# The first pair's v in another PSUM bank, its bias added in the copy by VectorE, and new orders of work

## What was changed

v of the first pair is written to PSUM bank 5 (v of the other pairs stays in bank 0), and the scores of graphs 0 and 1 no longer wait for the copy of v. VectorE makes the copy of v for all four pairs and adds bv in it, from a tile that a transfer of 128 KB fills with bv in every row. The product with Wo and the sum with bo are gone, and x0 gets bo itself. The lists of all engines and the order of the loads are new.

```diff
 LOADS = (
-    "x0T0 wq0 wk0 wq1 wk1 wv bv cols x0T1 b1l adj0 w2 wo w1l x0T3 b1h rows adjT x0T2 x0_0 adj wv2 wqk2 x0_2 w1 bv2",
+    "x0T0 wq0 wq1 wk0 cols wk1 w2 adj0 wv adj x0T1 adjT bv w1l rows wo b1l wqk2 x0_0 x0T2 wv2 b1h x0T3 x0_2 bv2 w1",
 )
 ORDER: first line of "P", start of "A" and of "V"
-        "qk@0 v@0 scores@0 bW scores@1 bvo bWT qk@2 probsT0@0 probsT1@0 M@0 v@2 ctx@0 wa scores@2 o@0 gram probsT1@1 probsT0@1 bias2 sT@0",
+        "qk@0 scores@0 bW scores@1 v@0 bWT qk@2 probsT0@0 probsT1@0 M@0 v@2 wa ctx@0 scores@2 o@0 gram probsT0@1 probsT1@1 bias2 scores@3",
-        "x0_high@0 wv_high qk@0 x0_high@2 v@0 wo_high exp1@0 bWc exp0@0 exp1@1 bW exp0@1 probsT0@0 probsT1@0 qk@2 v@2 ctx_high@0 w1l_high",
+        "x0_high@0 qk@0 wv_high exp0@0 bWc x0_high@2 exp1@0 bW exp1@1 qk@2 probsT0@0 probsT1@0 wo_high exp0@1 ctx_high@0 w1l_high x0_high@4",
-        "wqk@0 x0_low wqk@1 wqk@2 wqk@3 qbias mask1@0 mask0@0 rsum1@0 mask1@1 mask0@1 rsum0@0 bo HT@0 wa w2c rsum0@1 rsum1@1 sumadj",
+        "wqk@0 x0_low wqk@1 wqk@2 qbias wqk@3 mask0@0 mask1@0 sumadj mask1@1 rsum0@0 mask0@1 rsum1@0 v@0 HT@0 wa w2c v@2 rsum1@1 rsum0@1",
...
-        bv_col, bo_rows = sb("bv_col", [128, KD]), sb("bo_rows", [128, DIM])
+        bv_rows = sb("bv_rows", [128, DIM])
...
+        def b_v(g):
+            return bank(0 if g else 5, 2, DIM)
...
-                "bv": (bv_col[:, :], bias[:, BV].rearrange("o (c p) -> (o p) c", p=128)),
+                "bv": (bv_rows[:, :], bias[:, BV].to_broadcast([128, DIM])),
...
             def x0b_pair(g):
-                pool.wait_ge(signal("bo_rows"), 1)
+                pool.wait_ge(signal("loaded_rows"), 16)
-                nc.gpsimd.tensor_tensor(x0[:, g:g + 2], x0[:, g:g + 2], bo_rows[:, :].unsqueeze(1).to_broadcast([128, 2, DIM]),
+                nc.gpsimd.tensor_tensor(x0[:, g:g + 2], x0[:, g:g + 2], row("bo").unsqueeze(1).to_broadcast([128, 2, DIM]),
...
             def v_pair(g):    # TensorE
-                    last = split_terms(bank(0, 2, DIM)[:, j], lambda l, c: x0s[:, g % 4 + j, l, c, :], lambda r, c: wvo_s[:, r, 0, c, :], KD)
+                    last = split_terms(b_v(g)[:, j], lambda l, c: x0s[:, g % 4 + j, l, c, :], lambda r, c: wvo_s[:, r, 0, c, :], KD)
             def scores(g):
-                pe.wait_ge(signal("v"), 2 * (g // 2) + 2)
+                if g > 1:
+                    pe.wait_ge(signal("v"), 2 * (g // 2) + 2)
...
-            def bvo(_):
...
-                for c in range(KD):
-                    last = nc.tensor.matmul(b_l1(0)[:, 0:DIM], bv_col[:, c:c + 1].to_broadcast([128, 128]), wvo_raw[:, 1, c, :], start=(c == 0), stop=(c == KD - 1))
             def wa(_):
-                pe.wait_ge(signal("bo_rows"), 1)
+                pe.wait_ge(signal("v"), 2)
...
-            def v_pair(g):    # ScalarE
-                act.wait_ge(signal("v_written"), g // 2 + 1)
-                if g > 2:
-                    act.wait_ge(signal("ctx_written"), g - 2)
-                nc.scalar.activation(v[:, g % 4:g % 4 + 2], bank(0, 2, DIM), ACT.Copy).then_inc(signal("v"), 2)
...
-            def bo_sum(_):    # VectorE
-                dve.wait_ge(signal("bvo_written"), 1)
-                dve.wait_ge(signal("loaded_rows"), 16)
-                nc.vector.tensor_tensor(bo_rows[:, :], b_l1(0)[:, 0:DIM], row("bo"), ALU.add).then_inc(signal("bo_rows"), 1)
...
+            def v_pair(g):    # VectorE
+                dve.wait_ge(signal("v_written"), g // 2 + 1)
+                dve.wait_ge(signal("loaded_bv"), 16)
+                if g > 2:
+                    dve.wait_ge(signal("ctx_written"), g - 2)
+                nc.vector.tensor_tensor(v[:, g % 4:g % 4 + 2], b_v(g), bv_rows[:, :].unsqueeze(1).to_broadcast([128, 2, DIM]), ALU.add).then_inc(signal("v"), 2)
```

More of the change, by code:

```diff
@@ L266, in _ @@
                 "b1h": (b1_raw[HIGH_ROW:HIGH_ROW + 1, :], bias[:, B1]), "b1l": (b1_raw[LOW_ROW:LOW_ROW + 1, :], bias[:, B1]),
-                "bv": (bv_col[:, :], bias[:, BV].rearrange("o (c p) -> (o p) c", p=128)), "bv2": (bv2_rows[:, :], bias[:, BV2].to_broadcast([128, DIM])),
+                "bv": (bv_rows[:, :], bias[:, BV].to_broadcast([128, DIM])), "bv2": (bv2_rows[:, :], bias[:, BV2].to_broadcast([128, DIM])),
             }
@@ L270, in _ @@
                 dst, src = transfers[name]
-                sp.dma_start(dst, src, allow_slow_non_contiguous=(name == "bv")).then_inc(signal("loaded_" + name), 16)
+                sp.dma_start(dst, src).then_inc(signal("loaded_" + name), 16)
             for g in range(GRAPHS):
@@ L630, in y3 @@
                 nc.tensor.matmul(ps[:, 2 + g % 2, 0:DIM], M[:, g, :], z3[:, g % 2, :], start=True, stop=True).then_inc(signal("y3"), 1)
-            def bvo(_):
-                pe.wait_ge(signal("loaded_wo"), 16)
-                pe.wait_ge(signal("loaded_bv"), 16)
-                for c in range(KD):
-                    last = nc.tensor.matmul(b_l1(0)[:, 0:DIM], bv_col[:, c:c + 1].to_broadcast([128, 128]), wvo_raw[:, 1, c, :], start=(c == 0), stop=(c == KD - 1))
-                last.then_inc(signal("bvo_written"), 1)
             def wa(_):
                 pe.wait_ge(signal("wa_col"), KD)
-                pe.wait_ge(signal("bo_rows"), 1)
+                pe.wait_ge(signal("v"), 2)
                 for c in range(KD):
@@ L711, in _ @@
                       "ctx": context, "o": projection, "sT": sT, "y1": y1, "z": y1W, "x2T": x2_transposed, "u": u_of, "v2": v2_of,
-                      "s2": scores2, "y2": y2, "mx": mx, "h": h_of, "hT": h_transposed, "hW": hW, "y3": y3, "wa": wa, "bvo": bvo, "gram": gram_of, "bias2": bias2, "bW": bW, "bWT": bWT_rows,
+                      "s2": scores2, "y2": y2, "mx": mx, "h": h_of, "hT": h_transposed, "hW": hW, "y3": y3, "wa": wa, "gram": gram_of, "bias2": bias2, "bW": bW, "bWT": bWT_rows,
                       "M": M_of, "Dinv": Dinv}
@@ L904, in _ @@
                       "w1_high": w1_high, "w2_high": w2_high, "b1": b1_parts, "wa": wa, "gram": gram_copy, "bias2": bias2, "bWc": bW_columns, "bW": bW,
-                      "M": M_copy, "qk": qk, "v": v_pair, "u": u_copy,
+                      "M": M_copy, "qk": qk, "u": u_copy,
                       "v2": v2_copy,
@@ L1200, in x4_norm @@
                 norm_apply("4", g, x4[:, g % 2], x4[:, g % 2]).then_inc(signal("normed4"), 1)
-            stages = {"wqk": wqk_parts, "x0_low": x0_first_low, "qbias": qbias, "bo": bo_sum, "wa": wa, "wa_sum": wa_total, "bias2_low": bias2_low, "b1_low": b1_low, "w2c": w2_centred,
+            stages = {"wqk": wqk_parts, "x0_low": x0_first_low, "qbias": qbias, "wa": wa, "wa_sum": wa_total, "bias2_low": bias2_low, "b1_low": b1_low, "w2c": w2_centred,
                       "sumadj": sumadj, "HT": HT_trio, "Dinv": Dinv_trio, "M": M_trio,
                       "mask0": lambda g: mask_half(g, 0), "mask1": lambda g: mask_half(g, 1),
-                      "rsum0": lambda g: rsum_half(g, 0), "rsum1": lambda g: rsum_half(g, 1), "ctx_low": ctx_low, "res1": res1,
+                      "rsum0": lambda g: rsum_half(g, 0), "rsum1": lambda g: rsum_half(g, 1), "v": v_pair, "ctx_low": ctx_low, "res1": res1,
                       "stats1": stats1, "x1": x1_norm, "t1": t1_of, "y1_low": y1_low, "a1T": a1T_of, "den": den_of, "rden1": rden1_of, "res2": res2,
```

## The computation

```python
x = _layernorm(x + _L0(x, adj))    # attention, 8 heads; scores * (adj + adj)
x = _layernorm(x + _L1(x, adj))    # A = exp(leaky(8*tanh((s_i+s_j)/8))) * adj; A @ x @ w
x = _layernorm(x + _L2(x, adj))    # adj * exp(q k^T), row-normalised, times v
x = _layernorm(x + _L3(x, adj))    # two hypergraph convolutions, 256 -> 512 -> 256

def _L0(x, adj):
    q, k, v = x @ Wq.T + bq, x @ Wk.T + bk, x @ Wv.T + bv
    attn = softmax((q @ k.T) * SCALE * (adj + adj))    # for each head
    return (attn @ v) @ Wo.T + bo
```

## Baseline

| what | value |
|---|---|
| time, median of 3 (lowest, highest) | 141.51 us (140.38, 141.53) |
| the profiled execution: its own time / span of its slowest core | 140.41 us / 138.6 us |
| spans of the 8 cores | 137.2 to 138.6 us |
| busy in the span: PE, DVE, ACT, POOL | 128.4, 110.2, 90.0, 91.8 us |
| instructions: PE, DVE, ACT, POOL | 1118, 476, 302, 178 |
| chain that ended last | PE 41%, POOL 30%, issue 13%, DMA 7% |
| input and output | 6.83 MB read, 1.05 MB written |

### One profiled run, no edit

The page is one execution under the profiler, slowest core; times in us unless marked ns, Lnnn a source line. Parts: engine busy times, 40 slices in busy tenths (PEclk is TensorE's granted clock), DMA queues, the critical chain, the costliest instruction groups (busy, mean ns, idle before and its releaser), DMA issues.

```text
span 138.6 us, 3892 instructions; the slowest of 8 cores (137.2 to 138.6 us)
## 1 busy us (share of the span) xinstructions
PE 128.4 (93%) x1118; PEld 116.9 (84%) x1118; DVE 110.2 (80%) x476; ACT 90.0 (65%) x302; POOL 91.8 (66%) x178
## 2 busy tenths in 40 slices
PE   5995799999999999999999999999999999999840
PEld 5994689989899989999889979899989998887820
DVE  0450639979989999978999989999798698998971
ACT  4136379899899999998889967544734371614200
POOL 4012183293896999998979995858976388445741
PEclk9999869999999999999999999999999999999996
DMA  3998999960000000000000000000000101100112
GB/s 60 217 95 235 293 252 230 348 254 1 0 5 0 2 2 0 7 0 7 0 0 5 0 2 0 2 5 0 2 2 5 38 0 38 43 12 25 40 38 76
DMA packets 5400, 8.12 MB, mean 59 GB/s; under 512 B 898, under 2 KB 3458, under 8 KB 5380
## 3 DMA queue, kind: packets, MB, share of 16 engines
q1 hardware_dynamic: 5380, 7.88, 21.6%
HBM read 6.83 MB, written 1.05 MB: 57 GB/s over the span
## 4 chain that ended last, share of the span: by engine, by line
PE 41%; POOL 30%; issue 13%; DMA 7%; SPq 3%; DVE 1%; POOLq 1%; DVEq 0%
PE ps L446 17%; DMA w_raw<-w_dram 7%; POOL probs L340 7%; POOL rstd L357 5%; POOL w_s L295 3%; SPq L271 3%; POOL vareps L349 3%; POOL x2s L295 3%; PE ps L680 2%; PE ps L503 2%; PE ps L563 2%; PE ps L492 2%; POOL x2b L398 2%; PE ps L597 2%; PE ps L630 2%
## 5 line engine op out<-in xcount | busy, mean ns | idle before, releaser
L821 ACT ACTIVATE probs<-probs,neg_max 128x128 f32<-128x128 f32 x64 | 24.8, 396 | 0.8 <-DVE neg_max L1041 0.8
L340 POOL TENSOR_TENSOR probs<-probs,rsum 128x512 f32<-128x512 f32 x16 | 16.8, 1059 | 8.0 <-DVE rsum L1048 8.0
L1036 DVE CUSTOM_DVE_ANT_0 probs<-ps,adj_s 128x128 f32<-128x128 f32 x64 | 14.7, 286 | 6.5 <-PE ps L492 6.5
L357 POOL TENSOR_TENSOR rstd<-vareps,minus_half 128x1 f32<-128x1 f32 x32 | 18.0, 564 | 1.9
L349 POOL TENSOR_TENSOR vareps<-mv,eps 128x1 f32<-128x1 f32 x32 | 7.2, 226 | 12.9 <-DVE mv L1020 12.6
L1025 DVE TENSOR_SCALAR x<-x,mv,rstd 128x256 f32<-128x256 f32 x32 | 13.3, 421 | 3.0 <-POOL rstd L357 2.9
L1014 DVE BATCH_NORM_STATS2 stats<-x 128x6 f32<-128x256 f32 x32 | 13.5, 421 | 0.3
L446 PE MATMUL ps<-w_s,hs 128*128 128x256 f32 x96 | 13.0, 285 | 0.0
L446 PE MATMUL ps<-w_s,mxs 128*128 128x512 f32 x48 | 12.5, 395 | 0.0
L821 ACT ACTIVATION_READ_ACCUMULATOR probs<-probs,neg_max 128x1 f32 x64 | 12.4, 194 | 0.0
L446 PE MATMUL ps<-x0s,wqk_s 128*128 128x256 f32 x96 | 12.4, 285 | 0.0
(11 more groups left out here) (162 smaller groups left out, 367.5 us busy)
## 6 DMA issues: line engine op xcount, KB each, us to landing
x0T<-xT_dram SPq DMA_DIRECT2D x4, 256.0 KB, 8.5
w_raw<-w_dram SPq DMA_DIRECT2D x2, 512.0 KB, 12.4
out_dram<-x SPq DMA_DIRECT2D x8, 128.0 KB, 1.9
x<-x_dram SPq DMA_DIRECT2D x1, 768.0 KB, 14.6
wqk_raw<-wqk_dram SPq DMA_DIRECT2D x4, 128.0 KB, 4.2
wvo_raw<-wvo_dram SPq DMA_DIRECT2D x2, 256.0 KB, 7.8
adjT_s<-adjT_dram SPq DMA_DIRECT2D x1, 512.0 KB, 10.4
wqk_raw<-wqk_dram SPq DMA_DIRECT2D x1, 512.0 KB, 13.5
```

The lines of the kernel that those rows point to most:

```text
L340: nc.gpsimd.tensor_tensor(probs[:, r, s], probs[:, r, s], rsum[:, r, s].to_broadcast([128, 4, N]), ALU.mult).then_inc(signal(f"probs{half} ...
L357: power = nc.gpsimd.tensor_tensor(rstd[n][:, r:r + 1], vareps[n][:, r:r + 1], minus_half[:, :], ALU.pow)
L821: last = nc.scalar.activation(probs[:, r, slot, :], probs[:, r, slot, :], ACT.Exp, bias=neg_max[:, r, slot:slot + 1], accum_out=row_sum[:, ...
L1036: last = nc.vector.tensor_tensor_reduce(probs[:, r, slot, :], ps[:, slot // 2, N * (slot % 2):N * (slot % 2) + N], adj_s[:, g], 1.0, LOWES ...
```

## A guess before measuring

It took the opening to be bound by a serial path through v, not engine throughput: 3.5 - 1.6 + 1.1 = 3.0 us earlier, about a quarter eaten, so 2.3 us less: 139.2 us against 141.51, range 136.8 to 141.9.

## Timing with the edit

The edit cost 3.0% of the run time.

The changed kernel took 145.66 us (median of 4, 144.15 to 146.19) against 141.52 us; the ratio is 1.030, with a 95% interval of 1.019 to 1.042. The profiled execution took 144.15 us, with a span of 142.4 us on its slowest core. In some executions of the kernel before, one die or both ran at a granted clock near 0.82; they are left out of every ratio and mean in this document.

What follows compares the result with a forecast made beforehand.

Steps and rivals of the forecast that it cites:

- The first scores: Opening: with v off their path, the scores of the first graph start about 3.5 us earlier, at 12.2 instead of 15.75.
- The v product behind them: Opening, behind the scores of graph 1: the first pair's v product still runs, estimated at 1.6 us given back.
- Q and k of the second pair: End of the opening: they start about 3.5 - 1.6 + 1.1 = 3.0 us earlier, 1.1 from dropping the bias product with Wo.
- The biases of q and k and the first adjacency block: Load order: they stand behind about as many bytes as in the old order, supporting the 3.5 us.
- The step that failed first: Opening: v's bias as a load; the forecast counted VectorE's adds but gave the transfer of its rows no time.
- the add of v's bias: VectorE: four adds estimated at 0.7 us each, replacing one of 0.40 us.
- An early start: Opening to end: the 3.0 us lead reaches the end in part, about a quarter or more eaten, leaving 2.3 us.
- the forecast had 1.6%: Whole kernel: 139.2 us predicted against 141.51, with faster by over 1% given 0.58.
- 20.0 of 20.0 us: Middle of the kernel: TensorE is busy throughout, VectorE 17.69 and ScalarE 18.67 us, so an early start should partly last.
- The way to the other side: Middle: VectorE carries v, delaying masks and layer norms; GpSimd's chain lengthens; with a reordered tail 143.2 us; slower over 1%: 0.17.
- The sign: Whole kernel: slower by over 1%, given a chance of 0.17; within 1% had 0.25.
- VectorE's busy time on the slowest core: VectorE: four adds gained and one lost, +2.4 us in sum on an engine that is nearly as full.

## Looking back

### Why the prediction was wrong

The main cause: the change turns the load of v's bias from 1 KB into 128 KB, read by every core from one row of 1 KB, 128 times, and puts the first v in VectorE's list ahead of work that TensorE needs next. In the profiled execution the load landed 2.4 to 3.9 us behind the one ahead of it on six cores of eight. VectorE stood for 2.0 to 3.8 us, and TensorE for 1.4 to 3.1 us behind it, on the slowest core with a fall of the granted clock to a mean of 0.66 from 22 to 32 us. On four cores TensorE stood another 0.6 to 2.1 us for work that stands behind the input of the third pair, a later load; two of these cores had not waited for the bias. With that transfer alone taken away, and the bias left out, the kernel took 142.0 us, a ratio of 1.003 (0.996 to 1.009) to the kernel before, in place of 1.030. How the loss divides between the wait for v and the loads queued behind the bias, which were late too, is not shown.

Point by point:

- The first scores were to start 3.5 us earlier, by taking v off their path. They started at 11.53 us against 15.75 on the slowest core, 4.2 us earlier, and 3.0 us earlier in the mean of eight cores. The v product behind them took 1.67 us, where 1.6 were estimated. Q and k of the second pair were to start 3.0 us earlier, and did so in the mean (17.17 against 20.16 us), 3.9 us on the slowest core. The core from which the forecast was read had spent 2.88 us on the v product at a granted clock near half, where another core of the same execution took 1.70 us.
- The biases of q and k and the first adjacency block were to stand behind about as many bytes as before. For the adjacency block that is so. The biases stand behind 640 KB of loads instead of 1024 KB. On the slowest core they landed at 10.4 us in the kernel before, just ahead of the copy of q at 10.6 us, and at 7.7 us in the changed one. There the copies of q and k ended at 11.5 us instead of 12.2, and these 0.7 us are what the first scores gained beyond 3.5.
- The step that failed first is the one left out of the sum: the prediction priced the add of v's bias at 0.7 us (it measured 0.69), and put the transfer of the rows that are added at nothing, without a reason. The load came 2.4 to 3.9 us late on six cores, and the kernel lost 3% by it. The same 128 KB, from 128 different rows, landed 0.2 to 0.5 us behind the load ahead on all cores, so bytes alone would have cost little; the repeated read did.
- An early start was to reach the end, less a quarter. This failed as well, and independently. Without the transfer of the bias, TensorE was 2.6 us ahead of the kernel before at 24 us in the mean of eight cores, 0.7 us at 59 us, and 0.6 us at the end in the profiled executions; over all executions the ratio was 1.003. With the input of the third pair loaded earlier too, the ratio was 0.994 (0.989 to 0.9995), 0.6% where the forecast had 1.6%. That TensorE counts as busy for 20.0 of 20.0 us in the kernel before was read as a limit that would carry the lead to the end. But most of the lead was lost between 37 and 59 us, in part to a wait of 0.7 to 0.8 us for VectorE that all eight cores show; the rest is open.
- The way to the other side was named as VectorE's load in the middle of the kernel, with 143.2 us. The sign came, and 145.66 us were measured, but not that way: behind 59 us nothing was lost. VectorE's busy time on the slowest core grew by 4.7 us instead of 2.4. With three of the four copies of v given back to ScalarE the kernel got slower, 1.031 (1.023 to 1.038) against 1.003 without that edit, so this does not show whether VectorE's adds cost anything in their place.
- The new orders as such: the kernel without the transfer has them and took as long as the kernel before. They are not what costs the 3%, though they may have part in the lead that is lost. With the old orders and loads, and v's change in them by the least edits, the kernel took 149.3 us (1.052), but the load of the bias was late there too and other waits came with it.

The Trainium skill, TensorE: Matmul & The Clock Gate, section "What's actually happening", says that an idle TensorE falls to 1.2 GHz. The trace agrees on the slowest core of the changed kernel, where 3.15 us of idle time were followed by a mean granted clock of 0.66 from 22 to 32 us. Another core, with stops of 1.4, 1.4 and 2.1 us, kept 0.999 over its whole span.

### What to carry to other kernels

An operand that moves from a computed value to a load has to be priced as a load: when it lands on the slowest core, and what stands behind its first user in that engine's list. A row that all partitions need, that is wanted early and that all cores ask for at once may land earlier when it is stored as 128 rows than when it is read 128 times, as it did here; its landing on every core is what decides, since a second load of the same form came in time. Time won in the opening counts only if the last of eight cores wins it too; so the spans and the waits of all cores are to be read, not those of one. Here one core's 4.2 us were 3.0 in the mean.

### What the hardware showed

- Reading one 1 KB row 128 times, on 8 cores at about the same time, landed 2.3 to 3.8 us behind the load ahead of it on all 8 cores in one run, and 2.4 to 3.9 us on six in another. In the latter the two spared cores were those on which the load ahead landed earliest (15.6 and 16.3 us; 16.9 to 18.6 us on the others), but in the former a core with that landing at 15.7 us was delayed as well. The load of 128 distinct rows added 0.2 to 0.5 us. A second load read in the same way, later in the same queue, added only 0.3 to 0.9 us. What makes the difference, and whether one core alone would see the delay, was not tried.
- The 16 parts of one 128 KB transfer can land over 7.3 us (14.6 to 21.9 us).
- From TensorE's first product of layer 1's A with x, at 36 to 41 us, every core of the changed kernel took 100.8 to 101.5 us to the end: this pipeline has no slack there that takes up an early loss, while a gain of 2.6 us at 24 us had shrunk to 0.7 us at 59 us in the kernel without the transfer.
- Stops of like length are not followed by the same clock: behind stops of 3.15 us on core 1 and 2.11 us on core 2 the granted clock fell (0.66 from 22 to 32 us and 0.66 from 24 to 29 us), behind one of 2.14 us on core 5 it did not.
